# A graph network's two convolutions: the first eight gathered columns of a quad get two places, and one layer's weights lie in SBUF at a time

## The chip, the core and the metric

The kernel runs on one core of a Trainium2 chip. Its engines are TensorE (PE in the profile; its weight loads are PEld), VectorE (DVE), ScalarE (ACT), GpSimd (POOL) and SyncE (SP). Each works through its own instructions in order, and they wait for each other by semaphores. DMA transfers are issued by SP, ACT and POOL and run on 16 DMA engines. The metric is the time of one execution on the device in microseconds (us), lower is better.

## The reference

`x` has 3125 nodes with 768 values each; 50000 edges go from `src` to `dst`, sorted by `dst`. Two blocks follow each other, each with a residual:

```
h = max(layernorm(x), 0)
x = x + gcn(relu(gcn(h, W1, b1)), W2, b2)     # two graph convolutions
h = max(layernorm(x), 0)
x = x + gat(h, W_fc, attn_l, attn_r, W_res)   # one attention layer, 12 heads of 64

gcn(h, W, b):  deg[n] = 1 + edges into n;  dinv = rsqrt(deg)
               out[n] = sum over edges s->n and n itself of dinv[s]*dinv[n]*(h @ W.T)[s]  + b
```

A convolution adds up rows of its neighbours and multiplies by a 768 x 768 matrix. All is done in fp32.

## The kernel before, in words

The nodes lie in SBUF as 25 tiles of 128. After a preparation (normalization, counting, and lists of edges) come two convolutions, conv a and conv b, written by one function `convolution`, then a short stage of features, then the attention. Since the product with W is linear, a convolution first sums the neighbours' rows and multiplies the sum by the weights.

For a tile of 128 destination nodes its edges are packed into a **quad**: 17 columns of 128 edges. Four **units** of 32 destination nodes have four columns each (units 0 to 3, columns 0 to 15), and a 17th column is shared by all four. Each column is one indirect DMA issued by POOL (L570), which gathers 128 rows of 768 floats (384 KB) from a table in HBM into the ring `ring_c`, one place per column. With these inputs every tile has one quad: 417 gathers in each convolution, 9 of them for the last, smaller tile.

One tile on TensorE, in order:

- the **own rows** (L655): the nodes' own rows are added to the sum, 16 matmuls by the identity;
- register loads and a loop over the tile's quads (L519 to L521);
- the **quad** (L655): for each column a one-hot matrix of 128 edges x 32 nodes (`hots`, made by DVE at L699 and L702) times the column's rows, four matmuls of 192 columns each: 16 for each unit, and 16 for the shared column;
- the **product** of the tile before with the weights (L687): 12 matmuls, 128 x 512 and 128 x 256.

An fp32 matmul makes two records in the trace: own rows 32, a quad 160, a product 24. DVE then turns the sum (L718) and adds the bias (L726, L730). The sum has two buffers in PSUM by the tile's parity.

What orders the gathers is POOL's one queue (`fetch`, L568 to L582). For quad q it waits for the list of indices (`slot_ready`), for each unit until PE is done with that unit of quad q-1 (`unit_done`, L577), asks its four columns, and at the end waits for `extra_done` and asks the shared one. The indices of a quad lie in two small lists, `slot[0]` (eight columns) and `slot[1]` (nine). ACT copies the next ones (L602) when the rows asked by the old ones have landed. POOL can thus run at most one quad ahead of PE, and place by place only.

SP loads the weights of both layers and both biases at the start of conv a (L593 to L598), and PE waits for its layer's at the first product (L681).

Of the kernel before, what the change touches and what calls it, by code (L numbers as in the profile page):

```python
# [12 lines left out]
P = 128  # L13
# [56 lines left out]
def gnn_kernel(nc, x, src, dst, w1t, b1, w2t, b2, wfc, wfct, attn_lt, attn_rt, wrest, out):  # L70
    ctx = ExitStack()

    def sb(stack, name, shape, dt=F32):
        return stack.enter_context(nc.sbuf_tensor(name, shape, dt))
# [4 lines left out]
    def sem(stack, name):  # L79
        return stack.enter_context(nc.semaphore(name))  # L80
# [11 lines left out]
    with ctx:  # L92
# [438 lines left out]
        s_w = [sem(by_conv, f"s_w{k}") for k in range(2)]  # L531

        def convolution(tag, table, layer, first):
            with ExitStack() as st:
                w, bias_b = weights[layer], biases[layer]
# [4 lines left out]
                rows_in = [sem(st, f"rows_in{s}{tag}") for s in range(US)]  # L540
                extra_in = sem(st, f"extra_in{tag}")
                unit_done = [sem(st, f"unit_done{s}{tag}") for s in range(US)]
                extra_done = sem(st, f"extra_done{tag}")
                slot_ready = [sem(st, f"slot_ready{t}{tag}") for t in range(2)]
                hot_ready = [sem(st, f"hot_ready{k}{tag}") for k in range(3)]
                s_own = sem(st, f"s_own{tag}")
                s_used = sem(st, f"s_used{tag}")
                s_tr = sem(st, f"s_tr{tag}")
# [9 lines left out]
                def units_of(j):  # L558
                    return LU if isinstance(j, int) and j == NT - 1 else US

                def block_of(par, s, g):
                    c0 = (s // 2) * 512 + (s % 2) * GB
                    return ps_sum[par][g * UD:(g + 1) * UD, c0:c0 + GB]
                with nc.Block() as block:

                    @block.gpsimd
                    def _(eng):
                        def fetch(q, nu):  # L568
                            def ask(t, k, landed):
                                eng.indirect_dma_start(out=ring[:, t * QH + k, :], out_offset=None, in_=table,  # L570
                                                       in_offset=bass.IndirectOffsetOnAxis(ap=slot[t][:, k:k + 1], axis=0)).then_inc(landed, 16)
                            for t in range(2):
                                eng.wait_ge(slot_ready[t], q + 1)
                                eng.sem_inc(passed, 1)
                                for s in range(2 * t, min(2 * t + 2, nu)):
                                    eng.wait_ge(unit_done[s], q + 1)
                                    eng.sem_inc(passed, 1)  # L577
                                    for c in range(CPU):
                                        ask(t, (s - 2 * t) * CPU + c, rows_in[s])
                            eng.wait_ge(extra_done, q + 1)  # L580
                            eng.sem_inc(passed, 1)
                            ask(1, QH, extra_in)  # L582
                        last = eng.value_load(qptr[0:1, NT - 1:NT], min_val=1, max_val=QMAX)
                        total = eng.value_load(qptr[0:1, NT:NT + 1], min_val=1, max_val=QMAX)
                        with eng.Fori(0, last) as q:
                            fetch(q, US)
                        with eng.Fori(last, total) as q:
                            fetch(q, LU)

                    @block.sync  # L590
                    def _(eng):
                        if first:
                            for k, (wt, bias) in enumerate(((w1t, b1), (w2t, b2))):  # L593
                                for g in range(US):
                                    eng.dma_start(weights[k][g * UD:(g + 1) * UD, :, :], wt[g * GB:(g + 1) * GB, :].rearrange("(b i) n -> i b n", i=UD)).then_inc(s_w[k], 16)
                                eng.dma_start(biases[k][:, :], bias.rearrange("(a n) -> a n", a=1).to_broadcast([P, D])).then_inc(s_w[k], 16)
                        eng.wait_ge(s_w[layer], 80)

                    @block.scalar
                    def _(eng):  # L600
# [15 lines left out]
                        def step(j):  # L616
                            if has(j, 0):
                                def follow(q):
                                    for t in range(2):
                                        for s in range(2 * t, min(2 * t + 2, units_of(j))):  # L620
                                            eng.wait_ge(rows_in[s], q * (16 * CPU) + 16 * CPU)
                                        if t == 1:
                                            eng.wait_ge(extra_in, q * 16 + 16)
                                        next_slot(t, q + 1)
# [21 lines left out]

                    @block.tensor
                    def _(eng):
                        for s in range(US):
                            eng.sem_inc(unit_done[s], 1)  # L650
                        eng.sem_inc(extra_done, 1)

# [5 lines left out]
                        def step(j, par):  # L658
                            if has(j, 0):
# [5 lines left out]
                                last.then_inc(s_used, 1)  # L665

                                def visit(q):
                                    for s in range(units_of(j)):
                                        eng.wait_ge(hot_ready[s // 2], q + 1)
                                        eng.wait_ge(rows_in[s], q * (16 * CPU) + 16 * CPU)  # L670
                                        for c in range(CPU):
                                            last = add(par, s, hots[s // 2][:, (s % 2) * CPU + c, :], ring[:, s * CPU + c, :])
                                        last.then_inc(unit_done[s], 1)
                                    eng.wait_ge(hot_ready[2], q + 1)
                                    eng.wait_ge(extra_in, q * 16 + 16)
                                    for s in range(units_of(j)):
                                        last = add(par, s, hots[2][:, s, :], ring[:, QX, :])
                                    last.then_inc(extra_done, 1)
                                quads_of(eng, j, visit)
                            if has(j, 1):  # L680
                                jj = j - 1  # L681
                                eng.wait_ge(s_w[layer], 80)
# [9 lines left out]
                    def _(eng):  # L692
# [12 lines left out]
                        def step(j, par):  # L705
                            if has(j, 0):
                                def follow(q):
                                    for t in range(-(-units_of(j) // 2)):
                                        eng.wait_ge(unit_done[min(2 * t + 1, units_of(j) - 1)], q + 2)
                                        next_hot(t, q + 1)  # L710
# [10 lines left out]
                            if has(j, 1):  # L721
                                jj = j - 1
                                eng.wait_ge(s_y, jj + 1)
                                eng.wait_ge(s_w[layer], 80)
# [14 lines left out]
                            next_hot(k, 0)  # L739
                        staged(eng, 1, step)  # L740

        convolution("a", table1, 0, True)
        convolution("b", table2, 1, False)
        by_conv.close()
        by_unit.close()
        with ExitStack() as st:
# [192 lines left out]
        with ExitStack() as st:  # L939
# [90 lines left out]
            def units_of(j):  # L1030
                return LU if isinstance(j, int) and j == NT - 1 else US
# [473 lines left out]
```

## Time and profile before

| | us |
|---|---|
| runs timed | 2599.81, 2608.11, 2637.66; median 2608.11 |
| the profiled execution | 2575.66, of which the span is 2573.7 |
| PE busy | 1838.8 (71% of the span) |
| POOL busy | 1220.0 (47%) |
| gathers of the convolutions (L570), 834 | 789.2 busy, 946 ns each |
| matmuls of quads and own rows, conv a and conv b (L655) | 4 large groups of 162.1 to 180.3 for the quads |
| products (L687) | 214.7 and 208.4 |

Conv a and its start lie between about 177 and 964 us of the span, conv b between about 966 and 1708 us; the attention fills most of the rest. A row of windows gives, for a stretch, each engine's busy time with the number of instructions, the granted clock of TensorE (PEclk, 1.00 is 2.4 GHz and 0.50 is 1.2 GHz) and the mean busy share of the 16 DMA engines. A row of waits names who waited for whom, the sum, the number of times and the longest. "Issue" is idle time in which the profile shows nothing that was waited for, "remote" a wait whose releaser it does not show.

### The profile page before, as it was taken

What the parts mean: (1) busy time and instruction counts of PE and PEld (TensorE: products, weight loads), DVE (VectorE), ACT (ScalarE), POOL (GpSimd) and SP (SyncE); (2) the same over time, 40 slices, a digit from 0 to 9 for tenths busy, and PEclk for the clock granted to TensorE, in tenths of its full rate; (3) what the DMA queues carried; (4) which work ended last, traced back from release to release, by engine and by line L of the source; (5) the groups of instructions that cost most, each with busy time, mean ns of one, the idle gap of its engine ahead of it and who ended that gap; (6) DMA issues with size and microseconds to landing.
All of it is one profiled execution on the core that took longest, in us unless ns stands there. A gap on an engine that the chain in (4) does not pass through costs nothing. (4 is left out here: it accounts for less than half of the span.)

```text
span 2573.7 us, 50476 instructions
## 1 busy us (share of the span) xinstructions
PE 1838.8 (71%) x17811; PEld 1067.2 (41%) x17812; DVE 840.5 (33%) x1283; ACT 533.6 (21%) x1716; POOL 1220.0 (47%) x1294
## 2 busy tenths in 40 slices
PE   3325788887777885888788887876277777667775
PEld 3313343444333342344444444456144444444444
DVE  9630000110000010111211121134365666665665
ACT  0300000000000000000000000015244555454555
POOL 2025554555454425555565555500655555555551
PEclk9998787888787797788888888789578888887888
DMA  4439776677676637777777777616778777787872
GB/s 162 155 96 306 234 240 218 225 247 246 217 231 218 217 128 252 231 248 252 235 251 252 259 240 246 231 66 257 256 255 273 250 265 252 265 274 263 264 255 94
DMA packets 140710, 587.00 MB, mean 228 GB/s; under 512 B 31465, under 2 KB 33217, under 8 KB 140539
## 3 DMA queue, kind: packets, MB, share of 16 engines
q0 software_dynamic: 100272, 497.49, 58.6%
q1 hardware_dynamic: 33285, 69.50, 7.7%
q10 hardware_dynamic: 7110, 19.43, 2.1%
q8 instruction: 27, 0.44, 0.1%
q14 instruction: 16, 0.13, 0.0%
HBM read 534.62 MB, written 51.71 MB: 228 GB/s over the span
## 5 line engine op out<-in xcount | busy, mean ns | idle before, releaser
L570 POOL DMA_INDIRECT ring_c<-table,slot_c x834 | 789.2, 946 | 728.9 <-issue 279.6
L1098 POOL DMA_INDIRECT ring<-table,slot x417 | 408.4, 979 | 312.2 <-PE ps_acc L1323 126.4
L1323 PE MATMUL ps_acc<-ring,hot_f 128*32 128x195 f32 x3136 | 252.3, 363 | 132.4 <-issue 94.0
L602 ACT ACTIVATE slot_c<-units 128x8 int32 (+1 forms) x104 | 21.7, 210 | 1431.4 <-DMA ring_c<-table,slot_c 1368.1
L699 DVE TENSOR_TENSOR hots<-iota,units 128x256 f32<-128x256 bf16 x102 | 43.2, 425 | 812.1 <-remote 337.5
L1222 ACT ACTIVATE ring<-ring,weight x1200 | 294.0, 336 | 5.3 <-issue 4.6
L1456 DVE TENSOR_TENSOR ring<-ring,ps_w 128x3120 f32 x73 | 248.1, 3398 | 19.8 <-ACT ps_w L1210 10.9
L655 PE MATMUL ps_sum0a<-ring_c,hots 128*32 128x192 f32 x2000 | 172.1, 388 | 99.3 <-issue 66.2
L655 PE MATMUL ps_sum1a<-ring_c,hots 128*32 128x192 f32 x1920 | 180.3, 385 | 68.9 <-issue 68.8
L655 PE MATMUL ps_sum0b<-ring_c,hots 128*32 128x192 f32 x2000 | 172.4, 394 | 78.6 <-issue 69.8
L1323 PEld LDWEIGHTS ps_acc<-ring,hot_f 128*32 128x32 f32 x3136 | 126.6, 117 | 239.8 <-issue 168.6
L687 PE MATMUL ps_ya<-weights,sum_ta 128*128 128x512 f32 (+1 forms) x600 | 214.7, 516 | 2.1 <-DVE nodes L726 2.1
L687 PE MATMUL ps_yb<-weights,sum_tb 128*128 128x512 f32 (+1 forms) x600 | 208.4, 504 | 2.1 <-DVE nodes L730 2.1
L655 PE MATMUL ps_sum1b<-ring_c,hots 128*32 128x192 f32 x1920 | 162.1, 385 | 60.3 <-issue 60.3
L655 PEld LDWEIGHTS ps_sum0a<-ring_c,hots 128*32 128x32 f32 x2000 | 87.0, 123 | 181.9 <-issue 153.6
L687 PEld LDWEIGHTS ps_ya<-weights,sum_ta 128*128 128x128 f32 x600 | 118.6, 202 | 101.9 <-issue 95.4
L655 PEld LDWEIGHTS ps_sum0b<-ring_c,hots 128*32 128x32 f32 x2000 | 93.1, 127 | 156.3 <-issue 138.6
L687 PEld LDWEIGHTS ps_yb<-weights,sum_tb 128*128 128x128 f32 x600 | 115.8, 197 | 96.5 <-issue 90.0
L655 PEld LDWEIGHTS ps_sum1a<-ring_c,hots 128*32 128x32 f32 x1920 | 80.5, 122 | 165.3 <-issue 152.8
L655 PEld LDWEIGHTS ps_sum1b<-ring_c,hots 128*32 128x32 f32 x1920 | 85.0, 124 | 134.9 <-issue 123.8
L1338 PE MATMUL ps_acc<-ring,hot_f 128*32 128x195 f32 x784 | 58.7, 380 | 16.4 <-issue 16.4
L1245 PE MATMUL ps_n<-wres_b,turned_g 128*128 128x128 f32 x300 | 62.2, 385 | 6.2 <-issue 6.0
(241 smaller groups left out, 1618.3 us busy)
## 6 DMA issues: line engine op xcount, KB each, us to landing
ring_c<-table,slot_c POOLq DMA_INDIRECT x834, 4.6
table<-ft SPq DMA_DIRECT2D x25, 396.0 KB, 2.7
table<-nodes SPq DMA_DIRECT2D x25, 384.0 KB
table<-nodes ACTq DMA_DIRECT2D x25, 384.0 KB
turned_table<-h_t SPq DMA_DIRECT2D x25, 384.0 KB, 2.3
turned_g<-turned_table SPq DMA_DIRECT2D x25, 384.0 KB
nodes<-in_x ACTq DMA_DIRECT2D x24, 384.0 KB
out_x<-nodes SPq DMA_DIRECT2D x24, 384.0 KB
```

What stands on the lines that cost most here:

```text
L570: eng.indirect_dma_start(out=ring[:, t * QH + k, :], out_offset=None, in_=table, in_offset=bass.IndirectOffsetOnAxis(ap=slot[t][:, k:k + 1 ...
L602: eng.activation(slot[t][:, :], units[:, ds(q, 1), t * QH:(t + 1) * QH + t].rearrange("p a c -> p (a c)"), ACT.Copy).then_inc(slot_ready[t ...
L655: last = eng.matmul(block_of(par, s, g), hot, rows[:, g * GB:(g + 1) * GB], start=start, stop=True, skip_group_check=True)
L687: last = eng.matmul(ps_y[:, c0:c0 + n], sum_t[:, k, :], w[:, k, c0:c0 + n], start=(k == 0), stop=(k == KB - 1))
L699: eng.tensor_tensor(hots[k][:, :, :].rearrange("p (s c) d -> p s c d", c=CPU), iota0[:, :].unsqueeze(1).unsqueeze(2).to_broadcast([P, 2, C ...
L1098: eng.indirect_dma_start(out=ring[:, b * RB + at * FROW:b * RB + (at + 1) * FROW], out_offset=None, in_=table3, in_offset=bass.IndirectOff ...
L1222: last = eng.activation(head, head, ACT.Copy, scale=weight[:, c, h:h + 1])
L1245: eng.matmul(ps_n[:, c0:c0 + P], turned[:, k * P:(k + 1) * P], wres_b[:, :], start=k % (KB // 2) == 0, stop=True, skip_group_check=True)
L1323: last = eng.matmul(acc_of(s, g), hot_f[:, c, s * UD:(s + 1) * UD], ring[:, x0 + g * GW:x0 + (g + 1) * GW], start=False, stop=True, skip_g ...
L1338: last = eng.matmul(acc_of(s, g), hot_f[:, CPU, s * UD:(s + 1) * UD], ring[:, x0 + g * GW:x0 + (g + 1) * GW], start=False, stop=True, skip ...
L1456: eng.tensor_tensor(mine, mine, given_w[:, 0:CPU, s * H:(s + 1) * H].unsqueeze(3).to_broadcast([P, CPU, H, FH]), ALU.mult).then_inc(scaled ...
```

## The change

The ring has 25 places instead of 17. The first eight columns of a quad (units 0 and 1) go to places 0 to 7 in even quads and 8 to 15 in odd ones; units 2 and 3 have 16 to 23, the shared column 24. POOL, ACT and PE choose by the quad's parity with an If and an Else (`by_parity`), and both arms are in each engine's code. The eight columns' landing is counted by one semaphore per place (`first_in`), PE's use of them by one (`first_done`), with a head start of two quads in place of one. Units 2, 3 and the shared column keep one place and their waits.

The weights and the bias become buffers of one convolution, loaded by SP at that convolution's start.

```diff
-        ring = sb(by_conv, "ring_c", [P, QC, D])
+        ring = sb(by_conv, "ring_c", [P, QC + QH, D])
-        weights = [sb(by_conv, f"weights{k}", [P, KB, D]) for k in range(2)]
-        biases = [sb(by_conv, f"biases{k}", [P, D]) for k in range(2)]
...
+                w = sb(st, f"w{tag}", [P, KB, D])
+                bias_b = sb(st, f"bias_b{tag}", [P, D])
...
+                def column(b, s, c):
+                    return b * QH + s * CPU + c if s < 2 else QH + s * CPU + c
+
+                def by_parity(eng, which, body):
+                    with eng.If(which < 1):
+                        body(0)
+                    with eng.Else():
+                        body(1)
+
+                def wait_first(eng, q, b):
+                    eng.wait_ge(first_in[b], q * (16 * CPU) + 32 * CPU - 16 * CPU * b)
...
-                            for t in range(2):
-                                eng.wait_ge(slot_ready[t], q + 1)
+                            def ask_first(b):
+                                for k in range(QH):
+                                    ask(0, k, column(b, k // CPU, k % CPU), first_in[b])
+                            eng.wait_ge(slot_ready[0], q + 1)
+                            eng.sem_inc(passed, 1)
+                            eng.wait_ge(first_done, q + 1)
+                            eng.sem_inc(passed, 1)
+                            by_parity(eng, eng.snap(q % 2), ask_first)
+                            eng.wait_ge(slot_ready[1], q + 1)
+                            eng.sem_inc(passed, 1)
+                            for s in range(2, nu):
+                                eng.wait_ge(unit_done[s], q + 1)
                                 eng.sem_inc(passed, 1)
...
+                        eng.sem_inc(first_done, 2)
+                        for s in range(2, US):
                             eng.sem_inc(unit_done[s], 1)
...
+                                    def first_units(b):
+                                        eng.wait_ge(hot_ready[0], q + 1)
+                                        wait_first(eng, q, b)
+                                        for s in range(2):
+                                            last = unit(b, s)
+                                        last.then_inc(first_done, 1)
+                                    by_parity(eng, eng.snap(q % 2), first_units)
...
-                        if first:
-                            for k, (wt, bias) in enumerate(((w1t, b1), (w2t, b2))):
-                                for g in range(US):
...
+                        wt, bias = (w1t, b1) if first else (w2t, b2)
+                        for g in range(US):
+                            eng.dma_start(w[g * UD:(g + 1) * UD, :, :], wt[g * GB:(g + 1) * GB, :].rearrange("(b i) n -> i b n", i=UD)).then_inc(s_w, 16)
+                        eng.dma_start(bias_b[:, :], bias.rearrange("(a n) -> a n", a=1).to_broadcast([P, D])).then_inc(s_w, 16)
+                        eng.wait_ge(s_w, 80)
```

On POOL, in the loop over conv a's full quads, the kernel before has (a row is one kind of instruction, with the semaphores it waits for; x3 is three more):

```order
L570 DMA ring_c<-table,slot_c 128x768 [waits slot_ready0a,unit_done0a]
L570 DMA ring_c<-table,slot_c 128x768 x3
L570 DMA ring_c<-table,slot_c 128x768 [waits unit_done1a]
L570 DMA ring_c<-table,slot_c 128x768 x3
L570 DMA ring_c<-table,slot_c 128x768 [waits slot_ready1a,unit_done2a]
L570 DMA ring_c<-table,slot_c 128x768 x3
L570 DMA ring_c<-table,slot_c 128x768 [waits unit_done3a]
L570 DMA ring_c<-table,slot_c 128x768 x3
L570 DMA ring_c<-table,slot_c 128x768 [waits extra_donea]
```

and the changed kernel at the same place:

```order
L567 REGISTER_ALU [waits slot_ready0a,first_donea]
L567 COMPARE_AND_BRANCH
L584 DMA ring_c<-table,slot_c 128x768 x8
L567 UNCONDITIONAL_BRANCH
L584 DMA ring_c<-table,slot_c 128x768 x8
L569 UNCONDITIONAL_BRANCH
L584 DMA ring_c<-table,slot_c 128x768 [waits slot_ready1a,unit_done2a]
L584 DMA ring_c<-table,slot_c 128x768 x3
L584 DMA ring_c<-table,slot_c 128x768 [waits unit_done3a]
L584 DMA ring_c<-table,slot_c 128x768 x3
L584 DMA ring_c<-table,slot_c 128x768 [waits extra_donea]
```

The waits for units 0 and 1 of the quad before are gone from the head of a quad; `first_donea` there stands for the quad before that. The waits before units 2 and 3 and before the shared column are as they were.

On TensorE, in conv a's loop over tiles, between the register loads and unit 2 of an odd tile's quad, the changed kernel has:

```order
L567 COMPARE_AND_BRANCH
L698 REGISTER_ALU
L573 ISA [waits hot_ready0a]
L679 MATMUL ps_sum1a<-ring_c,hots 32x192 [waits first_in0a]
L679 MATMUL ps_sum1a<-ring_c,hots 32x192 x31
L567 UNCONDITIONAL_BRANCH
L698 REGISTER_ALU
L573 ISA [waits hot_ready0a]
L679 MATMUL ps_sum1a<-ring_c,hots 32x192 [waits first_in1a]
L679 MATMUL ps_sum1a<-ring_c,hots 32x192 x31
L569 UNCONDITIONAL_BRANCH
```

Before, 32 matmuls in a row stood there with a wait at the first of each unit. Now there are a branch, 32 matmuls of one arm, and a jump; one wait covers both units' rows.

## Rows read from the trace of the kernel before

**Rows 1.** The page's head: span and instructions of the profiled execution.

```profile
span 2573.7 us, 50476 instructions
```

**Rows 2.** Windows of the products (L687), steady part of conv a and conv b.

```profile
254.10:931.00 676.90, 189.49 (x529) 104.64 (x529) 0.81 0.70 230
1040.90:1674.70 633.80, 182.73 (x529) 101.72 (x529) 0.85 0.74 243
```

**Rows 3.** Waits: POOL in conv a, POOL in conv b, PE in conv a.

```profile
POOL ring_c L570 <- PE ps_sum1a L655: 78.7, 11, 9.2
POOL ring_c L570 <- PE ps_sum0a L655: 77.0, 12, 8.0
...
POOL ring_c L570 <- PE ps_sum1b L655: 66.8, 12, 8.2
POOL ring_c L570 <- PE ps_sum0b L655: 59.1, 12, 8.1
...
PE ps_sum0a L655 <- issue: 66.1, 137, 1.1
PE ps_sum1a L655 <- issue: 66.1, 146, 1.3
```

**Rows 4.** Timeline of POOL: start, length, line, operation, count, idle before.

```profile
649.45 0.94 POOL L570 DMA_INDIRECT ring_c<-table,slot_c  x1 [2.55 <-remote]
650.70 0.94 POOL L570 DMA_INDIRECT ring_c<-table,slot_c  x1 [0.30 <-issue]
...
664.34 0.95 POOL L570 DMA_INDIRECT ring_c<-table,slot_c  x1 [8.96 <-PE ps_sum1a L655]
```

**Rows 5.** Windows: product, own rows, quad of three tiles; last tile's quad. PE, PEld, DVE, ACT, POOL.

```profile
618.90:627.10 8.20, 8.20 (x31) 4.69 (x28) 0.29 (x1) 0.00 (x0) 4.16 (x5) 0.97 0.74 239
627.10:629.10 2.00, 1.49 (x33) 0.91 (x32) 1.92 (x3) 0.57 (x2) 0.00 (x0) 1.00 0.01 3
629.10:650.20 21.10, 14.45 (x160) 6.78 (x160) 0.89 (x3) 1.52 (x3) 12.08 (x13) 0.76 0.73 242
1099.90:1108.30 8.40, 8.40 (x29) 4.75 (x32) 0.29 (x1) 0.00 (x0) 6.27 (x8) 0.95 0.89 298
1108.30:1110.30 2.00, 1.42 (x32) 0.85 (x32) 1.95 (x3) 0.00 (x0) 0.48 (x1) 1.00 0.88 304
1110.30:1127.50 17.20, 13.22 (x160) 8.41 (x160) 2.83 (x5) 1.27 (x3) 9.47 (x11) 0.72 0.70 235
1156.00:1164.00 8.00, 8.00 (x29) 4.50 (x28) 0.29 (x1) 0.00 (x0) 5.99 (x7) 1.00 0.87 287
1164.00:1167.20 3.20, 2.31 (x37) 1.08 (x37) 1.69 (x3) 0.00 (x0) 0.95 (x1) 1.00 0.88 294
1167.20:1183.50 16.30, 12.08 (x161) 6.69 (x161) 3.09 (x6) 1.26 (x3) 9.07 (x10) 0.79 0.68 236
1684.60:1688.10 3.50, 3.50 (x81) 2.70 (x82) 2.49 (x5) 0.00 (x0) 0.00 (x0) 1.00 0.00 0
```

**Rows 6.** Windows in one quad, instructions on the ring alone: PE, PEld, POOL.

```profile
1110.30:1114.30 4.00, 3.99 (x96) 3.96 (x97) 1.18 (x2) 1.00 0.27 88
1115.00:1124.00 9.00, 5.41 (x27) 1.60 (x26) 5.68 (x7) 0.65 0.95 339
1124.00:1127.00 3.00, 2.84 (x35) 2.67 (x35) 1.72 (x2) 0.50 0.53 154
```

**Rows 7.** The instruction queue; a branch of the attention on PE (ns, min/median/max).

```profile
q8 instruction: 27, 0.44, 0.1%
...
L1041 PEldq COMPARE_BRANCH  x114: 65/169/460, 1840.2 to 2556.9; - x114
L1041 PEldq ALU_OP  x25: 47/49/50, 1840.1 to 2541.7; - x25
```

**Rows 8.** DMA issues of weights and biases; the window of conv a's start.

```profile
weights<-in_w1t SPq DMA_DIRECT2D x4, 576.0 KB
weights<-in_w2t SPq DMA_DIRECT2D x4, 576.0 KB
...
biases<-in_b SPq DMA_DIRECT2D x2, 384.0 KB
...
200.00:235.00 35.00, 15.47 (x159) 8.14 (x159) 0.85 (x2) 1.43 (x4) 15.29 (x17) 0.88 1.03 351
```

More of the change, by code:

```diff
@@ L525, in gnn_kernel, with convolution @@
         by_conv = ExitStack()
-        ring = sb(by_conv, "ring_c", [P, QC, D])
+        ring = sb(by_conv, "ring_c", [P, QC + QH, D])
         hots = [sb(by_conv, f"hots{k}", [P, n, UD]) for k, n in enumerate((2 * CPU, 2 * CPU, US))]
         slot = [sb(by_conv, f"slot_c{t}", [P, QH + t], I32) for t in range(2)]
-        weights = [sb(by_conv, f"weights{k}", [P, KB, D]) for k in range(2)]
-        biases = [sb(by_conv, f"biases{k}", [P, D]) for k in range(2)]
-        s_w = [sem(by_conv, f"s_w{k}") for k in range(2)]
-        def convolution(tag, table, layer, first):
+        def convolution(tag, table, first):
             with ExitStack() as st:
-                w, bias_b = weights[layer], biases[layer]
+                w = sb(st, f"w{tag}", [P, KB, D])
+                bias_b = sb(st, f"bias_b{tag}", [P, D])
                 own = sb(st, f"own{tag}", [P, D])
@@ L539, in convolution @@
                 ps_y = pb(st, f"ps_y{tag}", 1024)
-                rows_in = [sem(st, f"rows_in{s}{tag}") for s in range(US)]
+                first_in = [sem(st, f"first_in{b}{tag}") for b in range(2)]
+                rows_in = {s: sem(st, f"rows_in{s}{tag}") for s in range(2, US)}
                 extra_in = sem(st, f"extra_in{tag}")
-                unit_done = [sem(st, f"unit_done{s}{tag}") for s in range(US)]
+                first_done = sem(st, f"first_done{tag}")
+                unit_done = {s: sem(st, f"unit_done{s}{tag}") for s in range(2, US)}
                 extra_done = sem(st, f"extra_done{tag}")
@@ L618, in follow, with first_landed @@
                                 def follow(q):
[L619 to L624, printed above, removed]
+                                    def first_landed(b):
+                                        wait_first(eng, q, b)
+                                        next_slot(0, q + 1)
+                                    by_parity(eng, eng.snap(q % 2), first_landed)
+                                    for s in range(2, units_of(j)):
+                                        eng.wait_ge(rows_in[s], q * (16 * CPU) + 16 * CPU)
+                                    eng.wait_ge(extra_in, q * 16 + 16)
+                                    next_slot(1, q + 1)
                                 quads_of(eng, j, follow)
@@ L667, in visit, with unit @@
                                 def visit(q):
-                                    for s in range(units_of(j)):
-                                        eng.wait_ge(hot_ready[s // 2], q + 1)
+                                    def unit(b, s):
+                                        for c in range(CPU):
+                                            last = add(par, s, hots[s // 2][:, (s % 2) * CPU + c, :], ring[:, column(b, s, c), :])
+                                        return last
+                                    def first_units(b):
+                                        eng.wait_ge(hot_ready[0], q + 1)
+                                        wait_first(eng, q, b)
+                                        for s in range(2):
+                                            last = unit(b, s)
+                                        last.then_inc(first_done, 1)
+                                    by_parity(eng, eng.snap(q % 2), first_units)
+                                    for s in range(2, units_of(j)):
+                                        eng.wait_ge(hot_ready[1], q + 1)
                                         eng.wait_ge(rows_in[s], q * (16 * CPU) + 16 * CPU)
-                                        for c in range(CPU):
-                                            last = add(par, s, hots[s // 2][:, (s % 2) * CPU + c, :], ring[:, s * CPU + c, :])
-                                        last.then_inc(unit_done[s], 1)
+                                        unit(0, s).then_inc(unit_done[s], 1)
                                     eng.wait_ge(hot_ready[2], q + 1)
@@ L676, in visit @@
                                     for s in range(units_of(j)):
[L677 removed]
+                                        last = add(par, s, hots[2][:, s, :], ring[:, QH + QX, :])
                                     last.then_inc(extra_done, 1)
@@ L681, in step @@
                                 jj = j - 1
-                                eng.wait_ge(s_w[layer], 80)
+                                eng.wait_ge(s_w, 80)
                                 eng.wait_ge(s_tr, jj + 1)
@@ L707, in follow @@
                                 def follow(q):
-                                    for t in range(-(-units_of(j) // 2)):
-                                        eng.wait_ge(unit_done[min(2 * t + 1, units_of(j) - 1)], q + 2)
-                                        next_hot(t, q + 1)
+                                    eng.wait_ge(first_done, q + 3)
+                                    next_hot(0, q + 1)
+                                    if units_of(j) == US:
+                                        eng.wait_ge(unit_done[US - 1], q + 2)
+                                        next_hot(1, q + 1)
                                     eng.wait_ge(extra_done, q + 2)
@@ L723, in step @@
                                 eng.wait_ge(s_y, jj + 1)
-                                eng.wait_ge(s_w[layer], 80)
+                                eng.wait_ge(s_w, 80)
                                 if first:
@@ L740, in _ @@
                         staged(eng, 1, step)
-        convolution("a", table1, 0, True)
-        convolution("b", table2, 1, False)
+        convolution("a", table1, True)
+        convolution("b", table2, False)
         by_conv.close()
```

18 lines of the change are left out of this document (6 added, 12 removed).

## The prediction

> **What bounds the kernel now.** I read the page's head first, then the waits inside the two convolutions, then one tile after another by stretches, and last the start of each convolution and the small rows on branches and code. The profiled execution took 2575.66 us, its span is 2573.7 us [rows 1]; the median of the three timed runs is 2608.11 us, 1.3% above it. The sum below is made against the profiled execution, and I carry the same saving over to the median. A change under 2% (52 us) can hardly be told from none here.
>
> Only the convolutions change. In the steady part of each, 22 tiles from one start of the product with the layer's weights to the 23rd, conv a needs 676.9 us and conv b 633.8 us [rows 2]: 30.77 and 28.81 us a tile. A tile is a chain on TensorE: the product (24 matmul records), the own rows (32), the quad (160).
>
> At first sight the gathers look held up by TensorE: POOL waits for PE for 78.7 + 77.0 us in conv a and 66.8 + 59.1 us in conv b, up to 9.2 us at a time [rows 3]. One such place is the 8.96 us between the 17th gather of a quad and the first of the next [rows 4]. That idle time is what the change takes away. But the other list of waits says who is really last: in conv a's steady part PE never waits for a gather. Its only idle time there is "issue", 66.1 us for each accumulator, in 283 pieces of at most 1.3 us [rows 3]. So POOL's idle time is not on the path by itself, and starting gathers sooner gives nothing unless it shortens PE's own work.
>
> It can, because PE's work on a quad takes as long as the gathers allow. With no transfers, the last tile's 80 matmuls take 3.5 us [rows 5], so a full quad would take 7.0 us. It takes 16.3 to 21.1 us. Inside one quad: 96 matmuls in 4.0 us before the next gathers flow (DMA share 0.27, clock 1.00), 27 in 9.0 us while they flow (share 0.95), 35 in 3.0 us after them (clock 0.50) [rows 6]. That is 24, 3 and 12 matmuls per us. Why the small matmuls nearly stop under gathers is not shown; that they do is. The product does not suffer: 24 records in 8.0 to 8.4 us at DMA shares from 0.74 to 0.89 [rows 5].
>
> In DMA-us (share times length), the tile at 618.9 has 6.1 under the product, none under the own rows, 15.4 under the quad, and takes 31.3 us. The tile at 1099.9 has 7.5, 1.8, 12.0 and takes 27.6. The one at 1156.0 has 7.0, 2.8, 11.1 and takes 27.5 [rows 5]. The sums are 21.5, 21.3 and 20.9, so about 21.2 DMA-us a tile whatever the order. A quad then costs 7.0 us plus 0.92, 0.85 or 0.84 us for each DMA-us in it, 0.87 in the mean. **What matters is where the transfers lie**: under the product they are nearly free, under the quad they cost almost their full length.
>
> **The change part by part.**
>
> *First eight columns in two places.* POOL asks for the first eight columns of quad q+1 once units 0 and 1 of quad q-1 are done, long past by then, so the 8.96 us wait goes and eight gathers follow the 17th directly, under the product and the own rows. Late next is the wait for unit 2 of the current quad: POOL stands there until PE has come through units 0 to 2, and the asks for units 2 and 3 and the shared column are queued behind it. PE is the one who would wait for those, but a tile later. Per tile: the product stays 8.2 us, now with gathers throughout at 0.89, 7.3 DMA-us. Own rows with the register loads before the quad: 2.0 and 3.2 us in the two tiles that had gathers there [rows 5]; I take 3.2, the dearer, since gathers will always be there, plus 0.3 us for the new branch (below), at 0.88: 3.1 DMA-us. Left for the quad are 21.2 - 7.3 - 3.1 = 10.8, so it takes 7.0 + 0.87 x 10.8 = 16.4 us. The tile: 8.2 + 3.5 + 16.4 = **28.1 us**. Conv a: (30.77 - 28.1) x 22 = 59 us. Conv b: (28.81 - 28.1) x 22 = 16 us. Conv b gains little because most of its tiles already look like the two fast ones.
>
> *Bounds of this term.* If transfers fill product and own rows wholly (8.2 + 3.5 DMA-us) and the price is 0.84, the quad takes 15.0 us and the tile 26.7: 136 us saved. At the other end the tile keeps the present mean of both layers, 29.8: nothing saved.
>
> *The branches.* PE gets one If per quad. In the attention stage a compare-and-branch on PE takes 169 ns (65 to 460) and a register operation 49 ns [rows 7]. One compare, one jump (between nothing and the 460 ns of the longest) and two register operations are 0.27 to 0.73 us. Part of it is covered by matmuls already queued, so I take 0.3, counted above; the upper end adds 0.4 x 44 = 18 us. On POOL the branch lies in its wait, on ACT in the wait for rows.
>
> *Waits merged.* One semaphore for units 0 and 1 instead of two: PE starts unit 0 only when unit 1's rows are in too. Nothing, since these rows now land a tile earlier. If that cover were gone, it would be four gathers of 1.25 us [rows 4], 5 us a tile.
>
> *Weights.* Each layer has 4 x 576 KB and a bias of 384 KB [rows 8], 2.75 MB. Conv a starts with full DMA queues (share 1.03, 351 GB/s between 200 and 235 us [rows 8]), so 2.75 MB less there is 7.8 us less; conv b's start gets them back, +7.8 us at most, hidden if the gathers leave room, since its product needs the weights only after the second quad. I take -8 and +8, with -8 to +8 as the net's bounds.
>
> Sum: 59 + 16 + 0 = 75 us. 2575.66 - 75 = 2501 us for the profiled execution, 2608.11 - 75 = **2533 us** for the median, 2.9% less.
>
> **Rivals.**
>
> *The stall only moves (no change).* POOL now stands before unit 2, after eight gathers that run on into the quad's beginning, where today the fast 96 matmuls are. If more than 12.8 of the 21.2 DMA-us stay in the quad, 8.2 + 3.5 + 7.0 + 0.87 x 12.8 = 29.8 us, the gain is gone: 2608 us. For it: the total of 21.2 DMA-us cannot shrink, and POOL's later waits remain (2.55 us before unit 3, [rows 4]). Against: in the slow tile the product has only 0.74 and the own rows 0.01, room that the earlier gathers must fill [rows 5].
>
> *The free stretch comes at half clock (slower).* Today the own rows and units 0 to 2 run at 1.00, just behind the product, before gathers flow. After the change PE does them at the end of a gather stretch, and there the granted clock has gone from 0.65 to 0.50, 1.2 GHz, with 35 matmuls in 3.0 us instead of 72 [rows 6]. If all 96 matmuls of units 0 to 2 ran so, they would take 8.2 us in place of 4.0: the tile 32.3 us, conv a 34 and conv b 77 us longer, 2719 us. It decides from 1.7 us, that is 40 of the 96: there 28.1 turns to 29.8, and from 68 of them it is over 2% slower. Against it: ten us under gathers at 3 per us do 30 of the 96, and the clock comes back once the matmuls run.
>
> *Code that does not stay loaded (slower).* The instruction queue moved 27 packets in the whole span, 0.1% of 16 engines [rows 7], about 1.5 us each: the present inner loops, with a branch each quad, fetch nothing per tile. The quad's code grows by 32 matmuls. If each tile had to wait for two such packets, 3 us, it would take 31.1 us and the whole 2666 us. The Trainium skill, "Runtime: NRT & Kernel Launch", section on instruction fetch mechanics, says that the instruction memory is only two cache lines and that a taken branch to a target outside them forces a fetch; by that rule every tile of this kernel would fetch already, before the change and more after it. The rows here disagree with its first half, so this gets little.
>
> *The change doesn't do it.* The first eight asks still need the new list of indices, which ACT copies only when the previous eight columns have landed. That copy waited on gathers alone, and those land a tile earlier now. If POOL still idled there, the tile stays as it is and the time with it.
>
> **How the numbers follow.** Tiles between 27.4 and 28.8 us: 0.50, nearly all of it over 2% faster (0.42). Tiles down to 26.7 us: 0.07. The stall only moves, or POOL still waits: 0.33, no change. Half clock: 0.07, of which 0.05 beyond 2%. Code fetched again: 0.03. Faster 0.49, within 2% 0.43, slower 0.08. The range goes from the lower bound, 2608 - 136 = 2472, to 2620, the no-change case with the upper price of the branch; outside lie most of the two slower rivals and the edges.
>
> **What the profile after would show.** Right: no POOL wait of several us before the first gather of a quad, one before unit 2 instead; DMA share near 0.9 under the product and the own rows in conv a too; at most 11 DMA-us in a quad; tiles near 28 us in both convolutions, so that conv a gains four times what conv b does. Wrong, if quads hold 13 DMA-us or more; if the matmuls behind the gathers run at a granted clock of 0.5 for most of units 0 to 2; if quads cost other than 0.87 us per DMA-us; or if the instruction queue shows a packet for each tile.

## The result, and the profile after

The changed kernel takes 2692.5 us (median of 10 runs, 2676.2 to 2709.4), the kernel before 2613.7 us in the same series: a ratio of 1.030, 95% interval 1.025 to 1.035. I had forecast 2533 us, with 2472 to 2620 as the range. It went the other way. Ratios here and below are of undisturbed executions alone, so that one of them (weights alone) is not the quotient of two medians.

The profiled execution grew from a span of 2573.7 us [rows 1] to 2704.3 us, 130.6 us more. First the windows of the products over the steady part of each convolution, 22 tiles as in [rows 2] (window and length, PE and PEld busy with their counts, granted clock, DMA share, GB/s):

```profile
249.20:979.70 730.50, 176.11 (x529) 98.46 (x529) 0.76 0.63 213
1086.20:1795.70 709.50, 176.19 (x529) 98.53 (x529) 0.77 0.65 219
```

That is 33.2 us a tile in conv a (30.8 before) and 32.25 in conv b (28.8 before): 53.6 + 75.7 = 129.3 us, all of the difference but 1.3 us. Nothing has to be looked for outside the tiles. The DMA share fell, from 0.70 to 0.63 and from 0.74 to 0.65.

Next, the waits of POOL in the same stretches, conv a and then conv b (sum, times, longest), against [rows 3]:

```profile
POOL ring_c L584 <- PE ps_sum0a L679: 130.0, 11, 12.6
POOL ring_c L584 <- PE ps_sum1a L679: 125.1, 10, 13.0
...
POOL ring_c L584 <- remote: 5.0, 14, 1.0
...
POOL ring_c L584 <- PE ps_sum1b L679: 115.9, 10, 12.4
POOL ring_c L584 <- PE ps_sum0b L679: 115.0, 11, 11.3
...
POOL ring_c L584 <- remote: 8.4, 16, 2.5
```

Before, the waits whose releaser the profile does not show were longer, in conv a and in conv b:

```profile
POOL ring_c L570 <- remote: 68.9, 38, 3.2
...
POOL ring_c L570 <- remote: 56.6, 24, 2.6
```

A change that was to let POOL run ahead left it waiting longer: for PE 255 us in conv a where it was 156, 231 in conv b where it was 126; with the other kind 260 where it was 225, and 239 where it was 182. POOL's timeline shows where (start, length, line, operation, count, idle time before):

```profile
1210.52 0.95 POOL L584 DMA_INDIRECT ring_c<-table,slot_c  x1 [12.04 <-PE ps_sum1b L679]
1211.77 0.94 POOL L584 DMA_INDIRECT ring_c<-table,slot_c  x1 [0.30 <-issue]
...
1219.29 1.02 POOL L584 DMA_INDIRECT ring_c<-table,slot_c  x1 [0.30 <-remote]
1220.61 0.95 POOL L584 DMA_INDIRECT ring_c<-table,slot_c  x1 [0.30 <-issue]
...
1230.63 0.95 POOL L584 DMA_INDIRECT ring_c<-table,slot_c  x1 [0.30 <-issue]
1242.24 0.95 POOL L584 DMA_INDIRECT ring_c<-table,slot_c  x1 [10.65 <-PE ps_sum0b L679]
```

There is one long wait a tile, before unit 2's first gather, and behind it 17 gathers without a pause from 1210.52 to 1231.6: nine for units 2, 3 and the shared column, and at once the next quad's first eight, which no longer wait for anything. Now the same tile by stretches, product, own rows, quad, as in [rows 5]:

```profile
1212.20:1220.10 7.90, 7.90 (x28) 4.48 (x24) 0.29 (x1) 0.00 (x0) 6.07 (x7) 1.00 0.88 287
1220.10:1236.00 15.90, 7.00 (x33) 2.35 (x32) 1.37 (x3) 0.21 (x1) 8.74 (x10) 0.64 0.80 276
1236.50:1244.00 7.50, 7.47 (x161) 5.31 (x161) 2.90 (x6) 0.66 (x2) 1.46 (x2) 0.89 0.21 57
```

The quad, 16 to 21 us before, takes 7.5 us with hardly a transfer in it. The 32 records of the own rows, 2.0 to 3.2 us with the loads in the tiles of [rows 5], take 15.9. Inside, matmuls on `ps_sum` alone:

```profile
1220.10:1221.00 0.90, 0.84 (x10) 0.37 (x10) 1.00 0.99 307
1221.00:1234.00 13.00, 4.69 (x12) 1.41 (x13) 0.63 0.90 312
1234.00:1236.00 2.00, 1.44 (x10) 0.57 (x9) 0.50 0.07 28
1236.50:1242.20 5.70, 5.67 (x124) 4.12 (x128) 0.86 0.23 69
1242.20:1243.90 1.70, 1.70 (x44) 1.10 (x36) 1.00 0.02 4
```

Ten at full speed, 12 in 13 us, ten at half clock behind the burst; only then the quad. The time of this tile is a loop between two engines: 20.1 us from the first ask to the 17th, 5.4 us until the own rows are through, 0.5 us of loads, 5.7 us until unit 2 is done and POOL may ask again. The sum is the 31.7 us between the asks at 1210.52 and 1242.24.

### The profile page after: what moved, and what is told of

It is laid out like the page before. It is cut to its first block and busy times, and to the rows that moved or that the text cites. A ratio compares the mean times of both kernels' runs of the same rounds, so it can differ in the third digit from the quotient of the medians.

```text
span 2704.3 us, 50850 instructions
## 1 busy us (share of the span) xinstructions
PE 1798.1 (66%) x17811; PEld 1066.8 (39%) x17812; DVE 840.0 (31%) x1283; ACT 536.4 (20%) x1716; POOL 1222.8 (45%) x1294
## 5 line engine op out<-in xcount | busy, mean ns | idle before, releaser
L721 PE MATMUL ps_yb<-wb,sum_tb 128*128 128x512 f32 (+1 forms) x600 | 200.1, 490 | 2.5 <-DVE nodes L766 2.1
L721 PE MATMUL ps_ya<-wa,sum_ta 128*128 128x512 f32 (+1 forms) x600 | 200.2, 490 | 2.1 <-DVE nodes L762 2.1
L679 PE MATMUL ps_sum0a<-owna,ident 128*32 128x192 f32 x416 | 74.5, 423 | 119.5 <-issue 101.8
L679 PE MATMUL ps_sum1a<-owna,ident 128*32 128x192 f32 x384 | 80.3, 433 | 102.7 <-issue 102.6
L721 PEld LDWEIGHTS ps_yb<-wb,sum_tb 128*128 128x128 f32 x600 | 111.9, 190 | 88.4 <-issue 82.0
L721 PEld LDWEIGHTS ps_ya<-wa,sum_ta 128*128 128x128 f32 x600 | 111.9, 190 | 88.0 <-issue 81.6
L679 PE MATMUL ps_sum1b<-ownb,ident 128*32 128x192 f32 x384 | 76.5, 444 | 98.1 <-issue 98.1
L679 PE MATMUL ps_sum0b<-ownb,ident 128*32 128x192 f32 x416 | 71.5, 427 | 98.8 <-issue 92.9
L679 PE MATMUL ps_sum0b<-ring_c,hots 128*32 128x192 f32 x2000 | 104.9, 363 | 38.2 <-DMA ring_c<-table,slot_c 20.2
L679 PE MATMUL ps_sum1a<-ring_c,hots 128*32 128x192 f32 x1920 | 112.0, 401 | 18.1 <-issue 18.1
```

Of the source, the lines that this page charges most:

```text
L679: last = eng.matmul(block_of(par, s, g), hot, rows[:, g * GB:(g + 1) * GB], start=start, stop=True, skip_group_check=True)
L721: last = eng.matmul(ps_y[:, c0:c0 + n], sum_t[:, k, :], w[:, k, c0:c0 + n], start=(k == 0), stop=(k == KB - 1))
```

## Experiments

Nine runs: one takes the weights alone, four move the gathers against TensorE's work, four take a gather apart. Line numbers differ a little between these kernels.

**Weights alone.** Edit to the kernel before: both layers' weights and biases out, each layer's loaded by its own convolution, the ring as before.

```
-        weights = [sb(by_conv, f"weights{k}", [P, KB, D]) for k in range(2)]
+                w = sb(st, f"w{tag}", [P, KB, D])
+                bias_b = sb(st, f"bias_b{tag}", [P, D])
```

> The kernel before with one part of the change alone: each layer's weights and bias are loaded at the start of its own convolution; the ring stays at 17 columns. Theory A (one burst: the changed ring lets POOL send all 17 gathers of a tile in one stretch behind unit 2, and the small matmuls nearly stop during it): the weights have no part in the loss, ratio to before 0.995 to 1.005, conv a's first tile some us earlier, conv b's as much later. Rival B (the loss comes from what else was added: weights loaded again, branches, longer code): 1.01 or more already here.

2587.2 us (median of four), ratio 0.984, interval 0.972 to 0.997. The loss is not here. Whether there is a gain stays open: the tiles of its profile are no shorter than those of [rows 2].

```profile
243.80:926.70 682.90, 196.40 (x529) 107.03 (x529) 0.80 0.69 228
1034.60:1690.00 655.40, 185.76 (x529) 102.90 (x529) 0.83 0.72 237
```

**The old gate.** Edit to the changed kernel, in POOL's `fetch`:

```
-                            eng.wait_ge(first_done, q + 1)
+                            eng.wait_ge(first_done, q + 2)
```

> The changed kernel, but POOL asks for the first eight columns of a quad only when units 0 and 1 of the quad just before it are done, as the kernel before did in effect; ring, branches, merged waits and weights stay as changed. Theory A: the burst of 17 falls apart into one of 8 that starts inside the quad and one of 9; own rows fall back from 15.7 to 1.5 to 2.5 us, the quad grows from 8.8 to 18 to 21 us, the tile 30 to 31.3 us, the whole 2620 to 2680 us. Rival B (branches and code): the tile stays at 32 to 33 us, the whole within 1% of 2692 us.

2635.1 us, ratio 1.010 (1.006 to 1.014); tiles of 31.3 and 31.0 us. As theory A has it in time, and B is out: all of the new code is still there. But the rest was not as I expected: the burst did not fall apart, and it lay elsewhere. The first ask of a burst on POOL's timeline, the last of the 16 that follow each other without a pause, and the tile around them, quad, product, own rows:

```profile
498.38 0.94 POOL L584 DMA_INDIRECT ring_c<-table,slot_c  x1 [7.34 <-issue]
...
517.12 0.95 POOL L584 DMA_INDIRECT ring_c<-table,slot_c  x1 [0.30 <-issue]
```

```profile
494.40:506.50 12.10, 9.06 (x160) 5.48 (x160) 0.85 (x2) 1.52 (x2) 6.30 (x7) 1.00 0.56 186
506.90:524.20 17.30, 13.22 (x24) 6.00 (x24) 0.29 (x1) 0.21 (x1) 9.43 (x10) 0.71 0.74 258
524.20:525.80 1.60, 1.56 (x33) 0.92 (x32) 1.46 (x3) 0.00 (x0) 0.00 (x0) 0.96 0.37 142
```

The gathers start 4 us into the quad, and the product behind them takes 17.3 us (16.3 and 16.5 in the means of 22 tiles) where the changed kernel takes 8.0. So the product is not immune to gathers: it took 8.0 us where it began 1.7 us behind the first ask (1210.52 and 1212.20 above), and 17.3 where it began 8.5 us behind it.

**The two places for the other half.** Edit: units 2 and 3 get the two places, units 0 and 1 keep one and their waits.

```
-                    return b * QH + s * CPU + c if s < 2 else QH + s * CPU + c
+                    return s * CPU + c if s < 2 else b * QH + s * CPU + c
```

> The kernel with weights loaded by layer, but units 2 and 3 have the two places and units 0 and 1 one. Theory A: the burst then starts when unit 0 is done, 32 matmuls into the quad; units 1 to 3 stand under it and the product comes after it with no gathers to hide: 0.7 + 1.4 + about 24 us of burst and landing + 3 us for matmuls left over + 8 us product + 1.5 us own rows, tile 36 to 39 us, the whole 2850 to 2980 us. Rival B (branches and code): the same number of branches as the changed kernel, so near 2692 us. The forecast's own law (quad 7 us plus 0.87 us for each DMA-us in it, all 21.2 of them): 25.4 + 8.2 + 2.0 + 0.5 = 36 us a tile too, so this run parts A from B and not from that law.

2922.5 us (two runs), ratio 1.118 (1.105 to 1.131); 818.90 / 22 = 37.2 us a tile in both convolutions. Quad, product, own rows:

```profile
421.40:448.50 27.10, 16.85 (x161) 7.20 (x161) 0.90 (x3) 1.54 (x3) 15.13 (x16) 0.65 0.72 247
448.50:457.30 8.80, 8.80 (x30) 4.88 (x32) 0.29 (x1) 0.21 (x1) 0.94 (x1) 0.91 0.15 45
457.30:458.80 1.50, 1.45 (x33) 0.88 (x32) 1.45 (x3) 0.00 (x0) 0.00 (x0) 1.00 0.00 0
```

The same number of places and of branches, and over 8% slower than the changed kernel: what decides is which wait opens the burst. Here it opens at the quad's start, and the product finds no gathers left to hide.

**A pause between nine and eight.** Edit to the changed kernel: POOL also waits, before a quad's first eight gathers, until TensorE has done four matmuls of the quad that runs.

```
+                            eng.wait_ge(begun, q + 1)
                             by_parity(eng, eng.snap(q % 2), ask_first)
...
+                                            if s == 0 and c == 0:
+                                                last.then_inc(begun, 1)
```

> The changed kernel, but POOL holds the first eight gathers until TensorE has done the first four matmuls of the quad that is then running, so that the product and the own rows come between the burst of 9 and that of 8. One more wait and nothing else. Theory A: nine gathers lie under the product, the own rows run freely in about 2 us, eight gathers lie under units 0 to 2: from unit 2 done 9.6 us to the product's end, 2 us own rows, 0.6 us loads, 10 us of asks, 4 us landing, some 1.5 us for the matmuls left: tile 27 to 28.5 us in both layers, the whole 2500 to 2560 us, faster than both. Rival B (branches and code): one more wait on POOL cannot help, 2690 us or more. Rival C (POOL's 17 asks and TensorE's quad are a loop that any idle time of POOL lengthens): the added idle time adds 2 to 3 us to a tile, 2780 to 2820 us.

2511.9 us, ratio 0.961 (0.952 to 0.970). That is 3.9% faster than the kernel before, and all that was added to the changed kernel is one more wait. POOL's timeline, and product, own rows, quad:

```profile
651.78 0.95 POOL L585 DMA_INDIRECT ring_c<-table,slot_c  x1 [2.58 <-remote]
...
661.88 0.95 POOL L585 DMA_INDIRECT ring_c<-table,slot_c  x1 [0.30 <-issue]
668.37 0.95 POOL L585 DMA_INDIRECT ring_c<-table,slot_c  x1 [5.54 <-issue]
```

```profile
655.40:663.40 8.00, 8.00 (x29) 4.50 (x28) 0.29 (x1) 0.00 (x0) 5.77 (x6) 1.00 0.95 312
663.40:665.70 2.30, 1.97 (x33) 1.25 (x32) 0.96 (x2) 0.00 (x0) 0.00 (x0) 1.00 0.73 256
666.70:683.60 16.90, 13.06 (x161) 6.63 (x161) 0.85 (x2) 2.05 (x4) 9.88 (x11) 0.80 0.67 228
```

The tile that I forecast (8.2, 3.5, 16.4) is this one in its times: 8.0, 2.3, 1.0 of loads, 16.9. The gathers lie the other way round, though: nine under the product and eight in the quad, where I had eight under the product. The steady parts are 624.00 and 612.10 us, 28.4 and 27.8 a tile. Rival C falls: with the idle time added, the tile became shorter and not 2 to 3 us longer. Whether the wait would help without the second places was not run.

**A shorter pause.** The same, but the wait ends with the product's last matmul but one.

```
+                                        if c0 > 0 and k == KB - 2:
+                                            last.then_inc(begun, 1)
```

> As own_gate, but POOL holds the first eight gathers only until TensorE has done the last but one matmul of the product, so that they start about 4 us earlier than in own_gate, and the pause behind the nine gathers shrinks from some 6 us to about 1 to 2 us. Theory D (the pause is what counts: TensorE may go on freely for some time after gathers start, and without a pause that time is used up under the product): own rows 8 to 15 us, tile 30 to 33 us, the whole 2600 to 2690 us. Rival E (only the order counts, product and own rows ahead of the second burst's landing): the loop is shorter by the 4 us that POOL idles less, tile 24.5 to 26.5 us, the whole 2360 to 2450 us.

2584.0 us, ratio 1.001 (0.998 to 1.003); tiles of 29.5 and 28.9 us. Both sizes missed: D had 30 to 33, E 24.5 to 26.5. The pause before the eight gathers was 1.7 us in conv a and 1.4 in conv b (means of 22, from 0.3 to 3.3; 3.20 in the tile below), where the run above had 4.0 and 2.5. The tile was 1.1 us longer than there, where E wanted it 4 us shorter; the own rows took 3.5 and 3.2 us (means), where D wanted 8 to 15. Product, own rows, quad:

```profile
436.80:444.80 8.00, 8.00 (x30) 4.54 (x32) 0.31 (x1) 0.00 (x0) 6.03 (x7) 1.00 0.89 294
444.80:450.00 5.20, 3.27 (x33) 1.89 (x32) 1.94 (x3) 0.21 (x1) 1.84 (x2) 0.80 0.62 215
450.00:467.30 17.30, 12.99 (x161) 7.47 (x161) 0.86 (x3) 1.88 (x3) 8.52 (x10) 0.76 0.64 211
```

So E is out, since starting the eight gathers earlier gained nothing, and D holds in its direction at most. This edit changes the place of the eight gathers and the pause together; which of the two costs the 1.1 us is not shown.

**Half the bytes, half the rows.** Edits to the changed kernel, in `ask`: rows of 384 floats in place of 768, or 64 rows in place of 128. The ring is zeroed once ahead, 16 us.

```
-                    eng.indirect_dma_start(out=ring[:, at, :], ..., in_=table, ... slot[t][:, k:k + 1]
+   half bytes:      ...(out=ring[:, at, 0:D // 2], ..., in_=table.rearrange("n (h d) -> (n h) d", h=2), ...
+   half rows:       ...(out=ring[0:P // 2, at, :], ..., in_=table, ... slot[t][0:P // 2, k:k + 1]
```

> The changed kernel, but each gathered row has half its length (128 rows of 1.5 KB in place of 128 of 3 KB, and of other places of the table; the other half of the ring is filled with zeros once ahead, some 20 us). Left out: half of every neighbour's row. Theory F (TensorE stands still because of the bytes that flow): DMA share and stall halve, own rows under 5 us, the tile falls to POOL's 17 asks, 21 to 25 us. Theory G (each gathered row costs the same whatever its length): own rows still 12 to 16 us, tile 31 to 34 us.

> The changed kernel, but each gather fetches 64 rows of 3 KB in place of 128 (same bytes as half_bytes, half as many rows; the other half of the ring is zeros). Left out: half of every unit's neighbours. Theory F (bytes): the same as half_bytes, whichever that is. Theory G (rows): own rows under 5 us, the tile 17 to 25 us, while half_bytes still shows 31 to 34 us. If neither run falls, the stall goes by the number of asks.

2712.8 and 2674.9 us (one run each; the kernel before in the same series 2582.0). The own rows of one tile in each, half bytes first:

```profile
418.70:434.70 16.00, 6.05 (x33) 2.19 (x32) 1.43 (x3) 0.21 (x1) 8.64 (x10) 0.67 0.44 129
```

```profile
539.40:555.40 16.00, 5.88 (x33) 2.01 (x32) 1.46 (x4) 0.21 (x1) 8.20 (x9) 0.66 0.43 125
```

At half the DMA share the own rows of these tiles stand as long as ever. In other tiles of the two runs they are shorter and the quad longer. In the means of 22 tiles, conv a and conv b, own rows and quad together take 22.9 and 23.2 us with half the bytes (own rows 10.6 and 11.7), 22.3 and 22.2 with half the rows (7.1 and 6.2), where the changed kernel has 24.5 and 23.7; the tile stays at 31 to 32 us. F and G are both out.

**Asks without transfers, transfers without asks.** Edits: 8 rows for each ask; or plain loads of 128 whole rows, by SP, in the same order with the same waits.

```
+   few rows:        ...(out=ring[0:P // 16, at, :], ..., in_=table, ... slot[t][0:P // 16, k:k + 1]
+   by SP:           eng.dma_start(out=ring[:, at, :], in_=table[k * P:(k + 1) * P, :]).then_inc(landed, 16)
```

> The changed kernel, but each gather fetches 8 rows of 3 KB in place of 128 (the rest of the ring is zeros). Left out: fifteen of sixteen neighbours. Theory H (TensorE stands still because of POOL's asks, whatever they move): asks of 0.9 us and 0.3 us between them as ever, 2 to 3 small matmuls per us while they last, tile 28 to 32 us, the whole 2580 to 2720 us, at a DMA share under 0.1. Theory I (because of the transfers): small matmuls run at 24 per us under the asks, and the tile falls to POOL's 17 asks, 20 to 23 us, the whole 2220 to 2320 us.

> The changed kernel, but the 17 gathers of a quad are plain loads of 128 whole rows each, asked by SP in the same order with the same waits; POOL has nothing to do in the convolutions. Left out: the gathering (the rows are always the first ones of the table). Theory H: no stall, small matmuls at 24 per us at a DMA share of 0.8 or more, own rows 1.5 to 2.5 us, tile 20 to 25 us, the whole 2220 to 2400 us. Theory I: own rows 12 to 16 us as in the changed kernel, tile 30 to 34 us, the whole 2600 to 2720 us.

2669.3 and 1974.4 us (one run each; the kernel before 2602.4). The own rows of one of the long tiles with few rows:

```profile
541.10:556.90 15.80, 6.77 (x33) 2.28 (x33) 1.14 (x3) 0.21 (x1) 7.74 (x9) 0.64 0.07 16
```

Product, own rows, quad with SP's loads:

```profile
331.80:339.80 8.00, 8.00 (x32) 4.51 (x30) 0.29 (x1) 0.21 (x1) 0.00 (x0) 1.00 1.03 416
339.80:341.30 1.50, 1.47 (x33) 0.90 (x32) 1.43 (x3) 0.00 (x0) 0.00 (x0) 1.00 1.03 416
342.10:348.80 6.70, 6.68 (x161) 5.34 (x161) 0.85 (x2) 1.88 (x3) 0.00 (x0) 1.00 1.03 416
```

With 16 GB/s and POOL asking, TensorE needs 15.8 us for 32 records; with 416 GB/s and POOL silent it runs at 24 matmul records per us and full clock, and the tile is 379.20 / 22 = 17.2 us. The tile shown first is not every tile: with few rows the own rows take 9.5 and 9.7 us on average, the quad 12.8 and 12.9, together 22.3 and 22.7 us, almost what they take in the changed kernel. Theory H, even beyond its numbers: **it is POOL's asking for indirect gathers that stops the small matmuls, not what the gathers move.** Theory I is out. SP's run changes two things at once, the engine that asks and the kind of transfer (indirect or plain); which of them frees TensorE is not shown.

## Why the prediction was wrong

*What bounds the kernel.* Right: PE is never idle for want of rows, and its work on the small matmuls takes as long as the gathers allow. But I had read the gathers by their DMA share, taking asks and transfers for one thing. The trace of before already held a row against that: between 1108.3 and 1110.3 us the share is 0.88, POOL has no more than the last 0.48 us of an ask in it, and the 32 records of the own rows take 1.42 us [rows 5]. The runs on few rows and on SP's loads settle it: the price goes with the asks. It is not paid ask by ask, though. Under them TensorE takes up work about 0.7 us apart or a multiple of that, with 1.25 us from ask to ask in the changed kernel and 1.17 us with few rows alike (two lines of PE's timeline from each):

```profile
1221.90 0.32 PE L679 MATMUL ps_sum0b<-ownb,ident 128*32 128x192 f32 x1 [0.93 <-issue]
1222.63 0.33 PE L679 MATMUL ps_sum0b<-ownb,ident 128*32 128x192 f32 x1 [0.40 <-issue]
```

```profile
543.28 0.33 PE L684 MATMUL ps_sum0a<-owna,ident 128*32 128x192 f32 x1 [1.01 <-issue]
544.70 0.33 PE L684 MATMUL ps_sum0a<-owna,ident 128*32 128x192 f32 x1 [1.09 <-issue]
```

*The wait that goes.* Right in part. The 8.96 us before a quad's first gather [rows 4] are gone, and POOL stands before unit 2 instead, as said. I did not follow that wait to its end. It opens late in each quad, and behind it nothing holds POOL for 17 gathers. My tile had eight of them under product and own rows and then a stop; a tile of these times occurs, but only once in conv b's steady part, its first, where a wait of 2.46 us before the shared column's gather still breaks the burst:

```profile
1086.20:1094.20 8.00, 8.00 (x30) 4.49 (x27) 0.03 (x1) 0.00 (x0) 5.63 (x6) 1.00 0.90 299
1094.20:1096.50 2.30, 2.00 (x33) 1.20 (x32) 1.36 (x4) 0.00 (x0) 0.69 (x1) 1.00 0.68 251
1097.20:1114.90 17.70, 11.87 (x161) 7.37 (x161) 2.92 (x6) 1.26 (x3) 8.91 (x10) 0.81 0.66 226
```

It ends with POOL held for 6.36 us until unit 2 is done, at 1113.13; from there 17 gathers go without a pause, and the next own rows take 15.8 us. The forecast's tile does not reproduce itself.

*The product at 8.2 us with 7.3 DMA-us.* Right: 8.0 us at a share of 0.88 (means of 22 tiles, 7.1 and 7.0 DMA-us). That the product does not suffer held for this place of the burst only, as the run with the old gate shows.

*The own rows at 3.2 us.* **This is the step that failed.** They took 15.7 us in conv a and 14.8 in conv b (means of 22 tiles). I took their price from two tiles in which POOL stopped asking during the own rows (0.48 and 0.95 us of its work in them [rows 5]), and called the longer the dearer row; yet they are the same small matmuls whose near standstill in the quad I had just read [rows 6]. I priced one kind of instruction in two ways.

*The quad at 16.4 us.* 8.8 and 8.9 us, with 1.3 and 2.3 DMA-us in it where I had 10.8. Together: product -0.2, own rows with loads and branch 16.4 in place of 3.5, quad -7.6: 5.1 us a tile above the 28.1 of the forecast, the 33.2 of conv a. A quad that runs freely does not pay for the own rows, because under a burst TensorE does nearly nothing, be it own rows or quad that stands first in its queue. The law of 0.87 us for each DMA-us held where the burst lies in the quad: it gave 36 us for the run with the other half doubled, and 37.2 came.

*The branch at 0.3 us.* The rest of a tile besides product, own rows and quad went from 0.53 to 0.69 us in conv a and from 0.77 to 0.55 in conv b (means of 22): no clear price. *Waits merged, weights:* no loss found; conv a's first product starts at 249.2 us, 4.9 earlier than in [rows 2].

*The rivals.* The half-clock rival's 2719 us is near the result, for another reason. The half clock is there, 10 records in 2.0 us behind the burst above, and the quad takes 8.8 us where SP's loads leave it 6.7: 2 us at most, against the 4.2 I had for it. "The stall only moves" named the right fear, put into the quad instead of the own rows, and took no change as the worst. Of my signs of being right, the wait at unit 2, the share under the product and the few DMA-us in the quad all came true; none of them looked at the length of the own rows. Code that is fetched again is out: the instruction queue moved 33 packets in all (packets, MB, share), 27 before [rows 7].

```profile
q8 instruction: 33, 0.54, 0.1%
```

Not settled: what in an ask stops TensorE, and why it takes hold only after a while: soon in a quad (96 matmuls freely, then 27 in 9.0 us [rows 6]), after ten us where the product comes first. Counted from the first ask of a burst to the first idle gap over 0.15 us, in conv a, it is 1.9 to 2.6 us and 37 to 45 matmul records in the quads of before, 10.3 to 11.0 us and 68 to 74 records in the changed kernel. The records differ less than the times, so it may be a number of instructions rather than a time; no run here shows which.

## What to carry to other kernels

Before freeing a wait, walk through the schedule until it repeats: the next wait on that queue opens somewhere, and everything behind it that has lost its own wait comes in one burst. Where a burst hurts what runs beside it, a wait in the right place can decide whether a new buffer gains or loses: the same ring gave +3.0% without a pause and -3.9% with it. When two suspects seem to go together in a trace, such as asks and transfers, look for the row that parts them, or part them in an experiment, before building a law on one of them.

## What the runs showed of the hardware

Indirect gathers asked by POOL, 0.86 us for 8 rows, 0.91 for 64 and 0.95 for 128, each with 0.30 us between, slow TensorE's short instructions from 24 matmul records per us to one to three, whether they move 16 or 312 GB/s. TensorE then takes up work in steps of about 0.7 us, at 1.25 us from ask to ask and at 1.17 alike. Plain loads from SP at 416 GB/s did not slow them at all. A product of long matmuls took 8.0 us where it began 1.7 us behind the first ask, and 17.3 us where it began 8.5 us behind it.

The Trainium skill, "SBUF — State Buffer", section "SBUF: two separate sides", says that engine ports and DMA ports are disjoint, so that a transfer does not slow a computation. The run with SP's loads agrees, 6.7 us for a quad at a DMA share of 1.03. The Trainium skill, "DMA: Bandwidth & Descriptors", section "SWDGE vs HWDGE vs iDMA", says that for a DMA issued from GpSimd its cores compute the descriptors and write them into rings in SBUF, and that DMAs from SP never touch this path. That is one way in which these two runs differ; no run here shows what in it holds TensorE.
